# Closing steps of a sequence one pipeline step later, the last two sequences' interleaved over two PSUM banks, and the tail's dummy matmuls removed

## The chip, the cores and the metric

The kernel runs on one NeuronCore of a Trainium2 chip. The metric is the device time of one execution in microseconds (us). The engines are TensorE (PE; its weight loads are PEld), VectorE (DVE), ScalarE (ACT), GpSimd (POOL) and SyncE (SP, which issues most DMAs). Each has its own program and they meet at semaphores.

## The reference

One decoder layer on x of 8 sequences by 256 tokens by 256 channels, float32:

```python
x = x + retention(layernorm(x), wq, wk, wv, theta)          # decayed causal scores, no softmax
x = x + cross_attention(layernorm(x), ctx, ...)             # 16 heads of 16, causal softmax, biases
x = x + moe_ffn(layernorm(x), gate_w, w1, w2)               # 16 experts of hidden 1024, top 1
```

The feed-forward part sends each token to the expert with the largest gate logit. An expert takes its first 160 tokens in token order, so a sequence's slots depend on the counts of the sequences in front of it.

## The kernel before

The program has three stages. Retention runs first, on pairs of sequences, and ends with the cross-attention's projections of the first pair. The attention stage then runs all eight sequences b through one software pipeline, from about 80 us to 290 us. The expert stage is last: it reads the token rows back from a DRAM table `slots`, expert after expert, and is a stream of matmuls (lines 1207 and 1231).

The attention stage is written as a loop over steps T (`STEPS`), twelve to a sequence (`BANKS`). Every engine walks the same T and issues, in its own program order, whatever is due at that T. On PE a step holds, in this order: `scores` of sequence T//12 (a score tile in one of the banks 0, 1, 6, of which `maxima` on DVE takes the row maxima), `shifted` for the work of 15 steps earlier (transposed scores in bank 2 or 3, of which ACT takes the exponential, L558, and POOL the causal selection, L439), a piece of the next pair's projections (`project`, only while T is under 72), then the closing steps (`visit`), then every twelfth step `maxima_turned` (L1054), and every third step `weigh` (the product with the values, L1097, copied by ACT as oT). A step without the rest is 0.56 to 0.67 us of PE. An engine's program is strictly in order, so a wait holds everything that stands behind it.

`scores` waits until DVE has read the tile of three scores earlier (`s_max`). The first `scores` of a pair (T = 24, 48, 72) waits besides for the DMAs that stack the split q and k (`stack_in`); these are issued by SP after DVE's `split` of the pair's last k piece. `maxima_turned(b)` waits for all maxima of sequence b, and `maxima_rows` on DVE (L759, L760) turns its result into the rows that a DMA carries into q.

`visit(b, v)` is one closing step of sequence b. All of them before the change work in PSUM bank 5 (`pair`), each sequence after the other:

- v = 0 and SECOND (L1110): transposes of the two halves of the attention's output; DVE divides by the denominators (L769, L770), giving o_n
- v = 1 (L1116): transposes of o_n, copied by ACT (L570)
- v = 2 (L1122): product with wo; DVE adds the residual (L779), takes the statistics (L781 to L785); POOL forms the deviation (NORM, L444, L445); DVE normalises (APPLY, L789)
- v = 3 (L1129): transposes of x3n, copied by ACT; SP sends the rows to the output (L320)
- v = 4 (L1135): gate logits; DVE finds the expert (L798 to L807), ACT the softmax sum (L577)
- v = 5 (L1146 to L1149): running counts; DVE forms the slots (L815 to L821, `slot_ok`), POOL scatters the rows (L454)

`PE_VISITS`, `DVE_VISITS`, `ACT_VISITS` and `POOL_VISITS` say how many steps after T = 12(b+2)+3 each of them is due. So v = 2 of sequence b is issued at T = 12(b+2)+11, the last step of a twelve, and the v = 0 of b at 12(b+2)+7. PE's v = 0 of every sequence but the first waits for `slot_ok` of the one in front, because of bank 5.

`stay_warm(n)` (L894) is n dummy matmuls of ones into bank 7. Five of them stand in each of the eighteen steps T = 97 to 114, 15 to 35 ahead of each closing step of the last sequence (`WARM_VISITS`, 130 in all), and 120 behind them all.

Of the kernel before, what the change touches and what calls it, by code (L numbers as in the profile page):

```python
# [25 lines left out]
P = 128  # L26
B, S, D = 8, 256, 256
# [11 lines left out]
NU = H // U  # L39
# [5 lines left out]
VW = 32  # L45
# [15 lines left out]
def decoder_layer(nc, x, ctx_in, wq1, wk1, wv1, theta, wq, bq, wk, bk, wv, bv, wo, bo,  # L61
# [6 lines left out]
    with ExitStack() as stack:  # L68
# [4 lines left out]
            return stack.enter_context(nc.semaphore(name))  # L73

        bank = [stack.enter_context(nc.psum_tensor(f"bank{i}", [P, 512], F32))[:] for i in range(8)]
        pair = bank[5].rearrange("p (q c) -> p q c", q=2)

        SCORE_BANK = (bank[0], bank[1], bank[6])
        cst = sb("cst", [P, C_END])
        ident = cst[:, C_ID:C_ID + P]  # L80
# [102 lines left out]
        oT = sb("oT", [P, 2, NU, S])  # L183
# [49 lines left out]
        s_pe, s_max, m_pe, m_ok = sem("s_pe"), sem("s_max"), sem("m_pe"), sem("m_ok")  # L233
# [261 lines left out]
        def _(act):  # L495
# [7 lines left out]
            def copy(dst, src):  # L503
                return act.activation(dst, src, ACT.Copy)  # L504
# [60 lines left out]
                copy(oT[:, b % 2, u, :], bank[4][:, 0:S]).then_inc(ot_ok, 1)  # L565

            def visit(b, v):
                if v == 1:
                    act.wait_ge(e2_pe, b + 1)
                    copy(oT2[:].rearrange("p q k t -> p q (k t)"), pair[:, :, 0:D]).then_inc(oT2_ok, 1)  # L570
                if v == 3:
                    act.wait_ge(e4_pe, b + 1)
                    copy(x3T[:].rearrange("p q k t -> p q (k t)"), pair[:, :, 0:D]).then_inc(x3T_ok, 1)
                if v == 4:
                    act.wait_ge(hot_ok, b + 1)
                    for q in range(2):
                        act.activation(gexp[:, q, :], pair[:, q, 0:E], ACT.Exp, bias=gsm[:, 1, q:q + 1],  # L577
                                       accum_out=gsm[:, 2, q:q + 1]).then_inc(gexp_ok, 1)
# [6 lines left out]
            for T in STEPS:  # L585
                if sums_at(T - 1) is not None:
                    heads_out(*divmod(sums_at(T - 1), NU))
                if weighed_at(T):
                    b, k = weighed_at(T)
# [24 lines left out]
        def _(dve):  # L614
# [146 lines left out]
                                         op0=ALU.mult, op1=ALU.subtract).then_inc(m_ok, 1)  # L761

            def visit(b, v):
                r = b % 2
                if v in (0, SECOND):
                    q = int(v == SECOND)
                    dve.wait_ge(e1_pe, 2 * b + q + 1)
                    heads = bank[5].rearrange("p (h w) -> p h w", w=VW)
                    link(dve.reciprocal(rden[:, q, :].rearrange("p (h a) -> p h a", a=1), heads[:, :, DH:DH + 1]))  # L769
                    dve.tensor_tensor(o_n[:, q, :].rearrange("p (h w) -> p h w", w=DH), heads[:, :, 0:DH],  # L770
                                      rden[:, q, :].rearrange("p (h a) -> p h a", a=1).to_broadcast((P, H, DH)),
                                      ALU.mult).then_inc(on_ok, 1)
                if v == 2:
                    dve.wait_ge(e3_pe, b + 1)
                    if b >= 2:
                        dve.wait_ge(row_out[r], 16 * (b // 2))
                        dve.wait_ge(scattered[r], 32 * (b // 2))
                    dve.wait_ge(xb_ok, 2 * b + 2)
                    link(dve.tensor_tensor(rec[:, r, :, 0:D], pair[:, :, 0:D], xs[:, 2 * b:2 * b + 2, :], ALU.add))  # L779
                    for q in range(2):  # L780
                        dve.bn_stats(st3[:, q, :], rec[:, r, q, 0:D]).then_inc(dve_c, 1)  # L781
                    chain[0] += 2
                    dve.wait_ge(dve_c, chain[0])
                    dve.bn_aggr(rec[:, r, 0, D:D + 2], st3[:, 0, :])
                    dve.bn_aggr(rec[:, r, 1, D:D + 2], st3[:, 1, :]).then_inc(x3_ok, 1)  # L785
                if v == APPLY:
                    dve.wait_ge(rstd3, b + 1)
                    for q in range(2):
                        last = dve.tensor_scalar(x3n[:, q, :], rec[:, r, q, 0:D], rec[:, r, q, D:D + 1],  # L789
                                                 rec[:, r, q, D + 1:D + 2], ALU.subtract, ALU.mult)  # L790
                    last.then_inc(x3n_ok, 1)
                    dve.tensor_copy(rec[:, r, :, D + 3:REC].bitcast(U32),
                                    cst[:, C_TOK + 2 * b:C_TOK + 2 * b + 2].rearrange("p (q a) -> p q a", a=1))
                if v == 4:

                    dve.wait_ge(e5_pe, b + 1)
                    for q in range(2):
                        dve.max(top[:, q, :], pair[:, q, 0:E]).then_inc(dve_c, 1)  # L798
                    chain[0] += 2
                    dve.wait_ge(dve_c, chain[0])  # L800
                    for q in range(2):
                        dve.max_index(topi[:, q, :], top[:, q, :], pair[:, q, 0:E]).then_inc(dve_c, 1)
                    chain[0] += 2
                    dve.tensor_scalar(gsm[:, 1, :], top[:, :, 0], -1.0, None, ALU.mult)
                    dve.wait_ge(dve_c, chain[0])
                    link(dve.tensor_copy(gsm[:, 0, :], topi[:, :, 0]))
                    dve.tensor_tensor(hot[:], iota_e.rearrange("p (a e) -> p a e", a=1).to_broadcast((P, 2, E)),  # L807
                                      gsm[:, 0, :].rearrange("p (q a) -> p q a", a=1).to_broadcast((P, 2, E)),
                                      ALU.is_equal).then_inc(hot_ok, 1)
                if v == 5:  # L810

                    dve.wait_ge(e6_pe, b + 1)
                    dve.wait_ge(gexp_ok, 2 * b + 2)
                    dve.wait_ge(hot_ok, b + 1)
                    dve.reciprocal(rec[:, r, :, D + 2:D + 3], gsm[:, 2, :].rearrange("p (q a) -> p q a", a=1))  # L815
                    link(dve.tensor_tensor(ahead[:], pair[:, :, 32:32 + E], hot[:], ALU.mult))
                    link(dve.tensor_reduce(gsm[:, 3, :], ahead[:], AX, ALU.add))
                    dve.tensor_scalar(gsm[:, 4, :], gsm[:, 3, :], float(CAP), FAR, ALU.is_ge, ALU.mult)
                    link(dve.scalar_tensor_tensor(out=gsm[:, 5, :], in0=gsm[:, 0, :], scalar=float(CAP),
                                                  in1=gsm[:, 3, :], op0=ALU.mult, op1=ALU.add))  # L820
                    dve.tensor_tensor(slot_u[:, 2 * b:2 * b + 2], gsm[:, 4, :], gsm[:, 5, :], ALU.add  # L821
                                      ).then_inc(slot_ok, 1)
                    if b + 1 < B:

                        if b == 0:
                            dve.wait_ge(ones_ok, 2)
                        link(dve.tensor_tensor(ahead[:, 0, :], hot[:, 0, :], hot[:, 1, :], ALU.add))
                        dve.tensor_tensor(seen[:, (b + 1) % 2, :], seen[:, b % 2, :], ahead[:, 0, :], ALU.add
                                          ).then_inc(seen_ok, 1)
# [59 lines left out]
        def _(pe):  # L889
            def stay_warm(products):  # L890

                for _ in range(products):
                    pe.matmul(bank[7][:, 0:P], ones_b[:], ones_b[:], start=True, stop=True)  # L894
# [203 lines left out]
                last.then_inc(pv_pe, 1)  # L1098

            def visit(b, v):  # L1100
                if v in (0, SECOND):
                    q = int(v == SECOND)
                    if q == 0:
                        pe.wait_ge(ot_ok, NU * (b + 1))
                        if b >= 1:
                            pe.wait_ge(slot_ok, b)
                    else:
                        pe.wait_ge(on_ok, 2 * b + 1)
                    for u in range(NU):
                        last = pe.transpose(bank[5][:, u * P:(u + 1) * P], oT[:, b % 2, u, q * P:(q + 1) * P], ident)  # L1110
                    last.then_inc(e1_pe, 1)
                if v == 1:
                    pe.wait_ge(on_ok, 2 * b + 2)
# [57 lines left out]
            for T in STEPS:  # L1171
                if scored_at(T) and T >= EARLY:
                    b, k = scored_at(T)
                    scores(b, k // 3, k % 3)
                if B * BANKS < T < (B + 1) * BANKS + LEAD + PE_VISITS[0]:

                    pe.wait_ge(m_ok, B)
                    stay_warm(WARM_TAIL)
                if weighed_at(T):
                    b, k = weighed_at(T)  # L1180
                    shifted(b, k // 3, k % 3)
# [70 lines left out]
LEAD = 3  # L1252
FIRST_PROJECTED = PAIRS - 2
NORM, APPLY, SECOND = 6, 7, 8

PE_VISITS = {0: 4, SECOND: 5, 1: 6, 2: 8, 3: 12, 4: 13, 5: 15}
DVE_VISITS = {0: 4, SECOND: 5, 2: 8, APPLY: 9, 4: 13, 5: 15}
ACT_VISITS = {1: 6, 3: 11, 4: 14}
POOL_VISITS = {NORM: 9, 5: 18}
SP_VISITS = {3: 12}  # L1260

PIECES = (2, 4, 6, 8, 11, 13, 15, 18, 20, 22)
NEXT_ROWS = (12, 13, 14, 15)
# [2 lines left out]

WARM_START = 60
WARM_VISITS = {0: 15, SECOND: 20, 1: 15, 2: 15, 3: 35, 4: 15, 5: 15}
WARM_TAIL = 5
WARM_SLOTS = 120  # L1270
STEPS = range((B + 1) * BANKS + LEAD + max(POOL_VISITS.values()) + 1)

def scored_at(T):
# [15 lines left out]

def visits_at(T, visits):

    return [(b, v) for b in range(B) for v, late in visits.items() if T == (b + 2) * BANKS + LEAD + late]

def piece_at(T):
# [56 lines left out]
```

## Time and profile before

| | us |
|---|---|
| median of 3 runs | 474.69 (468.89, 474.69, 475.74) |
| profiled execution, device time | 464.78 |
| profiled execution, span from first to last instruction | 463.0 |
| PE busy | 412.9 (89%) |
| DVE busy | 234.8 (51%) |
| ACT busy | 149.0 (32%) |
| POOL busy | 159.9 (35%) |
| mean granted TensorE clock | 0.979 of full speed |

A share of busy time is a mean over stages of unlike limits. The chain that ended last gives PE 56% of the span, DVE 19%, DMA 10%. A timeline row has the start in us from the span's start, the time it takes in us, engine, line, operation, tiles, shape and count; in brackets the idle time of the engine before it and who ended it. A chain row has start, length and what.

### The profile page before, as it was taken

The page shows a single profiled execution, that of the slowest core. Times are in us where ns is not written, and L with a number is a line of the kernel's source. Part 1 is how long each engine was busy: PE and PEld are TensorE (multiplying, and loading weights), DVE is VectorE, ACT ScalarE, POOL GpSimd, SP SyncE. Part 2 cuts the span into 40 slices and gives each one's busy share as a digit, 9 for nine tenths or more (in the row PEclk, how much of TensorE's full clock was granted, in tenths as well). Part 3 has the DMA queues.
Part 4 walks back from the last instruction along what each step waited for, and adds up shares of the span by engine and source line. Part 5 has one row for each costly group of instructions (what it writes and reads, how often), then busy time and mean ns, then how long its engine had stood idle before and what let it go on. Part 6 is the DMA issues. An engine that isn't in the chain of part 4 may idle for free.

```text
span 463.0 us, 8780 instructions
## 1 busy us (share of the span) xinstructions
PE 412.9 (89%) x3463; PEld 348.3 (75%) x3482; DVE 234.8 (51%) x627; ACT 149.0 (32%) x309; POOL 159.9 (35%) x236
## 2 busy tenths in 40 slices
PE   6899989797997989997988887799999999899991
PEld 6798568445754776575666677799998999899990
DVE  4779566786669585979784433112111221112310
ACT  1211521253745365635465421012121221121210
POOL 3636641263447344554543521102211112111121
PEclk9999999989998899999999999899999999999997
DMA  7940164465015500470101106695766787656100
GB/s 239 325 113 1 46 177 102 177 168 155 3 48 159 160 26 27 113 203 29 49 18 33 44 21 205 210 373 189 253 219 219 248 299 245 230 205 220 27 16 10
DMA packets 53112, 64.83 MB, mean 140 GB/s; under 512 B 5212, under 2 KB 47981, under 8 KB 53072
## 3 DMA queue, kind: packets, MB, share of 16 engines
q1 hardware_dynamic: 50080, 60.09, 41.5%
q0 software_dynamic: 2304, 3.85, 2.6%
q8 instruction: 28, 0.46, 0.4%
q10 hardware_dynamic: 688, 0.33, 0.3%
q14 instruction: 12, 0.10, 0.1%
HBM read 42.87 MB, written 9.51 MB: 113 GB/s over the span
## 4 chain that ended last, share of the span: by engine, by line
PE 56%; DVE 19%; DMA 10%; issue 6%; POOL 4%; ACT 3%; SPq 2%; DVEq 0%; POOLq 0%; ACTq 0%
PE bank L1207 11%; PE bank L1231 10%; PE bank L1011 4%; DMA region_q<-slots 4%; DMA out_dram<-region_q 3%; PE bank L1122 3%; PE bank L1097 3%; PE bank L1017 2%; PE bank L933 2%; DVE mx L751 2%; PE bank L943 2%; PE bank L1110 2%; PE bank L1076 2%; DVE x3n L789 2%; PE bank L1042 2%
## 5 line engine op out<-in xcount | busy, mean ns | idle before, releaser
L485 POOL DMA_INDIRECT out_dram<-region_q x32 | 29.1, 910 | 137.4 <-DVE region_q L871 132.5
L439 POOL TENSOR_SCALAR_AFFINE_SELECT pT<-pT 128x256 f32<-128x256 f32 (+1 forms) x96 | 47.8, 511 | 54.2 <-ACT pT L558 53.4
L862 DVE TENSOR_SCALAR region_q<-region_q 80x256 f32<-80x256 f32 x32 | 11.7, 406 | 105.5 <-DMA region_q<-slots 104.1
L558 ACT ACTIVATE pT<-bank 128x512 f32<-128x512 f32 x96 | 55.4, 598 | 24.5 <-PE bank L1076 15.5
L504 ACT ACTIVATE region_q<-bank 128x320 f32<-128x320 f32 (+1 forms) x40 | 18.8, 469 | 104.3 <-PE bank L1231 63.6
L751 DVE TENSOR_REDUCE mx<-bank 128x2 f32<-128x512 f32 x64 | 42.6, 681 | 2.7 <-PE bank L1042 2.6
L1231 PE MATMUL bank<-region_q,region_k 128*128 128x160 f32 x256 | 36.4, 300 | 0.0
L1207 PE MATMUL bank<-region_q,region_k 128*128 128x160 f32 x256 | 36.1, 299 | 0.0
L1207 PEld LDWEIGHTS bank<-region_q,region_k 128*128 128x128 f32 x256 | 35.2, 190 | 0.0
L1231 PEld LDWEIGHTS bank<-region_q,region_k 128*128 128x128 f32 x256 | 35.0, 190 | 0.0
L605 ACT ACTIVATE region_q<-bank 128x480 f32<-128x480 f32 (+1 forms) x32 | 16.1, 504 | 55.9 <-PE bank L1207 55.9
L894 PE MATMUL bank<-ones_b 128*128 128x128 bf16 x400 | 29.3, 231 | 1.4 <-POOL seen L368 1.4
L894 PEld LDWEIGHTS bank<-ones_b 128*128 128x128 bf16 x400 | 26.2, 105 | 2.9 <-POOL seen L368 1.4
L504 ACT ACTIVATE oT<-bank 128x256 f32<-128x256 f32 (+1 forms) x40 | 16.9, 424 | 33.1 <-PE bank L1097 28.2
L1097 PE MATMUL bank<-pT,region_v 128*32 128x128 f32 (+1 forms) x512 | 27.4, 332 | 0.0
L747 DVE TENSOR_REDUCE mx<-bank 128x4 f32<-128x512 f32 x32 | 21.7, 679 | 6.6 <-PE bank L1033 6.4
L1042 PE MATMUL bank<-region_k,region_q 96*128 96x256 bf16 x128 | 25.0, 277 | 0.0
L1076 PE MATMUL bank<-region_q,region_k 98*128 98x256 bf16 x128 | 25.0, 276 | 0.0
L430 POOL TENSOR_TENSOR qk<-qk,parts 128x512 f32<-128x512 f32 x16 | 20.0, 1248 | 8.8 <-ACT parts L550 8.8
L454 POOL DMA_INDIRECT slots<-rec,slot_u x16 | 16.5, 1031 | 17.8 <-DVE slot_u L821 13.3
L1097 PEld LDWEIGHTS bank<-pT,region_v 128*32 128x32 f32 x512 | 13.4, 109 | 12.0 <-issue 4.2
L1207 PE MATMUL bank<-region_q,region_w 128*128 128x160 f32 x128 | 19.8, 317 | 0.5 <-ACT region_q L504 0.5
(156 smaller groups left out, 845.1 us busy)
## 6 DMA issues: line engine op xcount, KB each, us to landing
region_k<-in_L_ffn_w_dram SPq DMA_DIRECT2D x16, 1024.0 KB, 7.5
region_w<-in_L_ffn_w_dram SPq DMA_DIRECT2D x8, 1024.0 KB, 7.7
region_v<-in_L_ffn_w_dram SPq DMA_DIRECT2D x8, 1024.0 KB, 6.6
region_q<-parts SPq DMA_DIRECT2D x48, 128.0 KB, 2.5
region_k<-parts SPq DMA_DIRECT2D x48, 128.0 KB, 2.4
slots<-blank SPq DMA_DIRECT2D x1, 2600.0 KB, 16.1
region_q<-slots SPq DMA_DIRECT2D x16, 162.5 KB, 2.5
xs<-in_x_dram SPq DMA_DIRECT2D x4, 512.0 KB, 5.6
```

Source lines behind the costliest of these rows:

```text
L439: pool.affine_select(out=view, in_=view, compare_op=ALU.is_ge, fill=0.0, base=0, pattern=[[0, heads], [1, P]], channel_multiplier=-1).then ...
L485: pool.indirect_dma_start(out=out_rows, out_offset=bass.IndirectOffsetOnAxis(ap=xd[:, e % 3, j, D + 3:REC].bitcast(U32), axis=0), in_=yo[: ...
L504: return act.activation(dst, src, ACT.Copy)
L558: act.activation(pT[:, n % 6, :], bank[2 + n % 2], ACT.Exp, scale=1.0 / D ** 0.5).then_inc(exp_ok, 1)
L747: dve.tensor_reduce(mx[:, b % 2, 0, U * u:U * u + U], SCORE_BANK[n % 3].rearrange("p (h k) -> p h k", h=U), AX, ALU.max).then_inc(s_max, 1)
L751: dve.tensor_reduce(mx[:, b % 2, 1, h:h + 2], SCORE_BANK[n % 3].rearrange("p (h k) -> p h k", h=2), AX, ALU.max).then_inc(s_max, 1)
L894: pe.matmul(bank[7][:, 0:P], ones_b[:], ones_b[:], start=True, stop=True)
L1042: last = pe.matmul(dst[:, i * S:(i + 1) * S], qst[0:KS, p % 2, h, o + P:o + S], kst[0:KS, p % 2, h, o:o + S], start=False, stop=(i == 1), ...
L1076: last = pe.matmul(dst[:, i * S:(i + 1) * S], kst[:, p % 2, h, o:o + P], qst[:, p % 2, h, o:o + S], start=True, stop=True)
L1097: last = pe.matmul(dst, lhs, rhs, start=(kt_ == 0), stop=(kt_ == 1), skip_group_check=True)
L1207: last = pe.matmul(bank[1 + f // 3][:, (f % 3) * CAP:(f % 3 + 1) * CAP], w1_s[e % WR][:, k, f * P:(f + 1) * P], xdT[:, k, :], start=(k == ...
L1231: last = pe.matmul(bank[4][:, k * CAP:(k + 1) * CAP], w2_s[e % WR][:, f, k * P:(k + 1) * P], hT[:, f, :], start=(f == 0), stop=(f == FT - ...
```

## The change

The closing steps' PE, DVE and ACT places v = 0, SECOND, 1, 2, APPLY and NORM move one step later for the sequences 0 to 5; v = 3, 4 and 5 stay, as SP's and the scatter's place do. The sequences 6 and 7 get a table of their own, `DRAIN`, the same for all engines. Sequence 7 uses bank 0, free once its maxima are taken, in place of bank 5, so its v = 0 no longer waits for the slots of sequence 6. The order on PE from T = 113 becomes v3(6), weigh, v4(6), v0(7), v5(6), SECOND(7), v1(7) and so on. The 90 dummies of T = 97 to 114 are gone; the 130 and the 120 stay. Waits that order the shared buffers are added; each names a step that stands earlier in the order.

```diff
+        def visit_bank(b):
+            return bank[0] if b == B - 1 else bank[5]
+        def pair_of(b):
+            return visit_bank(b).rearrange("p (q c) -> p q c", q=2)
...
                 if v == 1:
                     act.wait_ge(e2_pe, b + 1)
+                    if b >= 1:
+                        act.wait_ge(e3_pe, b)
...
                 if v == 3:
                     act.wait_ge(e4_pe, b + 1)
+                    if b >= 1:
+                        act.wait_ge(e5_pe, b)
...
                     dve.wait_ge(e1_pe, 2 * b + q + 1)
+                    if b >= 1:
+                        dve.wait_ge(e2_pe, b)
...
                     dve.wait_ge(rstd3, b + 1)
+                    if b >= 1:
+                        dve.wait_ge(e4_pe, b)
...
                     dve.wait_ge(e5_pe, b + 1)
+                    if b >= 1:
+                        dve.wait_ge(gexp_ok, 2 * b)
+                        dve.wait_ge(e6_pe, b)
...
-                        if b >= 1:
+                        if b == B - 1:
+                            pe.wait_ge(s_max, 3 * NU * B)
+                        elif b >= 1:
                             pe.wait_ge(slot_ok, b)
...
-                if B * BANKS < T < (B + 1) * BANKS + LEAD + PE_VISITS[0]:
-                    pe.wait_ge(m_ok, B)
-                    stay_warm(WARM_TAIL)
...
-PE_VISITS = {0: 4, SECOND: 5, 1: 6, 2: 8, 3: 12, 4: 13, 5: 15}
-DVE_VISITS = {0: 4, SECOND: 5, 2: 8, APPLY: 9, 4: 13, 5: 15}
-ACT_VISITS = {1: 6, 3: 11, 4: 14}
-POOL_VISITS = {NORM: 9, 5: 18}
+PE_VISITS = {0: 5, SECOND: 6, 1: 7, 2: 9, 3: 12, 4: 13, 5: 15}
+DVE_VISITS = {0: 5, SECOND: 6, 2: 9, APPLY: 10, 4: 13, 5: 15}
+ACT_VISITS = {1: 7, 3: 11, 4: 14}
+POOL_VISITS = {NORM: 10, 5: 18}
+DRAIN = {0: 4, SECOND: 6, 1: 8, 2: 10, NORM: 11, APPLY: 11, 3: 14, 4: 15, 5: 18}
...
-    return [(b, v) for b in range(B) for v, late in visits.items() if T == (b + 2) * BANKS + LEAD + late]
+    return [(b, v) for b in range(B) for v, late in visits.items()
+            if T == (b + 2) * BANKS + LEAD + (DRAIN[v] if b >= B - 2 else late)]
```

## Rows read from the trace of the kernel before

**Rows 1.** Head of the page: the span.
```profile
span 463.0 us, 8780 instructions
```

**Rows 2.** Waits of PE, 112 to 290 us: total us, times, longest.
```profile
PE bank L1110 <- DVE slot_u L821: 5.8, 7, 1.3
PE bank L1129 <- DVE x3n L789: 4.0, 4, 1.8
PE bank L1033 <- DMA region_k<-parts: 3.4, 3, 1.4
```

**Rows 3.** Timeline of PE, closing steps from the one v3 to the next.
```profile
212.44 0.61 PE L1129 MATMUL bank<-cst,x3n 128*128 128x128 f32 x4
...
218.88 0.63 PE L1110 MATMUL bank<-cst,oT 128*128 128x128 f32 x4 [1.26 <-DVE slot_u L821]
...
220.32 0.66 PE L1110 MATMUL bank<-cst,oT 128*128 128x128 f32 x4 [0.26 <-DVE o_n L770]
...
222.37 0.61 PE L1116 MATMUL bank<-cst,o_n 128*128 128x128 f32 x4
...
223.92 1.89 PE L1122 MATMUL bank<-wo_s,oT 128*128 128x256 f32 x8
225.65 0.38 PE L1054 MATMUL bank<-cst,mx 128*16 128x128 f32 x2
225.96 0.86 PE L1097 MATMUL bank<-pT,region_v 128*32 128x256 f32 x16
226.97 0.39 PE L1033 MATMUL bank<-region_k,region_q 96*128 96x128 bf16 x4 [0.16 <-issue]
...
230.94 0.66 PE L1129 MATMUL bank<-cst,x3n 128*128 128x128 f32 x4 [0.69 <-DVE x3n L789]
```

**Rows 4.** Timeline of DVE in the same period.
```profile
223.34 1.29 DVE L751 TENSOR_REDUCE mx<-bank 128x2 f32<-128x512 f32 x2 [0.31 <-PE bank L1042]
226.06 0.41 DVE L759 TENSOR_SCALAR mrow<-bank 16x256 bf16<-16x256 f32 x1 [1.43 <-PE bank L1054]
...
226.85 0.67 DVE L779 TENSOR_TENSOR rec<-bank,xs 128x512 f32<-128x512 f32 x1
...
229.75 1.13 DVE L789 TENSOR_SCALAR x3n<-rec 128x256 f32<-128x256 f32 x2 [0.59 <-POOL rec L445]
```

**Rows 5.** Timeline of PE around T = 72.
```profile
205.36 1.89 PE L1122 MATMUL bank<-wo_s,oT 128*128 128x256 f32 x8
...
209.33 0.39 PE L1033 MATMUL bank<-region_k,region_q 96*128 96x128 bf16 x4 [1.07 <-DMA region_k<-parts]
```

**Rows 6.** Timeline of PE around T = 48.
```profile
158.75 1.89 PE L1122 MATMUL bank<-wo_s,oT 128*128 128x256 f32 x8
...
162.64 0.39 PE L1033 MATMUL bank<-region_k,region_q 96*128 96x128 bf16 x4 [1.00 <-DMA region_k<-parts]
...
166.20 0.60 PE L1129 MATMUL bank<-cst,x3n 128*128 128x128 f32 x4
```

**Rows 7.** Timeline of PE, sequence 6's v4 to sequence 7's v1.
```profile
267.74 1.07 PE L1135 MATMUL bank<-gwT,x3T 128*128 128x16 f32 x8 [0.41 <-ACT x3T L504]
...
270.73 0.17 PE L1146 MATMUL bank<-hot,before_b 128*128 128x16 bf16 x1 [0.46 <-issue]
...
272.11 0.63 PE L1110 MATMUL bank<-cst,oT 128*128 128x128 f32 x4 [0.26 <-DVE slot_u L821]
...
273.69 0.61 PE L1110 MATMUL bank<-cst,oT 128*128 128x128 f32 x4
...
275.11 0.66 PE L1116 MATMUL bank<-cst,o_n 128*128 128x128 f32 x4
```

**Rows 8.** The chain that ended last: start, length, what.
```profile
272.74 1.12 PE bank L894 x20
```

**Rows 9.** Busy us by stretch: PE, PEld, DVE, ACT, POOL, then clock and DMA.
```profile
144.00:146.00 2.00, 0.42 (x1) 0.00 (x0) 1.93 (x11) 0.24 (x2) 1.40 (x2) 1.00 0.92 272
...
150.00:152.00 2.00, 2.00 (x7) 1.64 (x6) 1.26 (x4) 0.60 (x1) 1.27 (x2) 0.50 0.49 125
```

More of the change, by code:

```diff
@@ L75, in decoder_layer @@
         bank = [stack.enter_context(nc.psum_tensor(f"bank{i}", [P, 512], F32))[:] for i in range(8)]
-        pair = bank[5].rearrange("p (q c) -> p q c", q=2)
+        def visit_bank(b):
+            return bank[0] if b == B - 1 else bank[5]
+        def pair_of(b):
+            return visit_bank(b).rearrange("p (q c) -> p q c", q=2)
         SCORE_BANK = (bank[0], bank[1], bank[6])
@@ L567, in visit @@
             def visit(b, v):
+                pair = pair_of(b)
                 if v == 1:
                     act.wait_ge(e2_pe, b + 1)
+                    if b >= 1:
+                        act.wait_ge(e3_pe, b)
                     copy(oT2[:].rearrange("p q k t -> p q (k t)"), pair[:, :, 0:D]).then_inc(oT2_ok, 1)
@@ L763, in visit @@
             def visit(b, v):
-                r = b % 2
+                r, pair = b % 2, pair_of(b)
                 if v in (0, SECOND):
@@ L767, in visit @@
                     dve.wait_ge(e1_pe, 2 * b + q + 1)
-                    heads = bank[5].rearrange("p (h w) -> p h w", w=VW)
+                    if b >= 1:
+                        dve.wait_ge(e2_pe, b)
+                    heads = visit_bank(b).rearrange("p (h w) -> p h w", w=VW)
                     link(dve.reciprocal(rden[:, q, :].rearrange("p (h a) -> p h a", a=1), heads[:, :, DH:DH + 1]))
@@ L1100, in visit @@
             def visit(b, v):
+                pair = pair_of(b)
                 if v in (0, SECOND):
@@ L1109, in visit @@
                     for u in range(NU):
-                        last = pe.transpose(bank[5][:, u * P:(u + 1) * P], oT[:, b % 2, u, q * P:(q + 1) * P], ident)
+                        last = pe.transpose(visit_bank(b)[:, u * P:(u + 1) * P], oT[:, b % 2, u, q * P:(q + 1) * P], ident)
                     last.then_inc(e1_pe, 1)
@@ L1268 @@
 WARM_VISITS = {0: 15, SECOND: 20, 1: 15, 2: 15, 3: 35, 4: 15, 5: 15}
-WARM_TAIL = 5
 WARM_SLOTS = 120
-STEPS = range((B + 1) * BANKS + LEAD + max(POOL_VISITS.values()) + 1)
+STEPS = range((B + 1) * BANKS + LEAD + max(DRAIN.values()) + 3)
 def scored_at(T):
```

## The prediction

> **What bounds the kernel now.** I read the page first, then PE's waits over the attention stage, then the timelines of PE and DVE over one whole period of twelve steps, and last the chain. PE is busy for 412.9 us of the span [rows 1], but the attention stage isn't a plain stream of matmuls. PE waits there for three things in the main: for the slots of the sequence in front ahead of v0, for x3n ahead of v3, and for the stacking DMAs [rows 2]. In the periods without projections (T from 72 on) one period takes 230.94 - 212.44 = 18.50 us [rows 3]. The reader is to see that v0, SECOND, v1, v2 and v3 stand at 218.88, 220.32, 222.37, 223.92 and 230.94, and that the two long stretches, v3 to v0 (6.44) and v2 to v3 (7.02), both end in a wait for DVE. So a period is the length of a loop of dependent closing steps, with PE's other work laid in between. The times at which PE reaches v0 and v2 matter, since everything behind them in the loop moves with them.
>
> **The change part by part.**
>
> *v2 one step later.* At present v2 is the last piece of a twelve, ahead of the turned maxima, the weighing and the next twelve's first scores. It covers the wait for the last maxima: they are two reductions of 0.6 us from 223.34 [rows 4], done long before v2 ends. Moved, v2 stands behind them. From v1 on, PE has then: the step's scores and shifted scores (0.56), of which the last reduction starts 0.43 us after the scores' first product and takes 0.6; PE waits for it, so that the turning begins some 1.7 us behind v1. Turning is 0.31 (225.65 to 225.96), weighing with its issue gap and the mask's product 1.01 less 0.23 (225.96 to 226.97), then the next step's scores and shifted scores 0.67, all [rows 3]. The sum is 1.7 + 0.3 + 0.8 + 0.15 + 0.65 = 3.6 us from v1 to v2, where it is 223.92 - 222.37 = 1.55 now: 2.05 later.
>
> A part comes back. DVE's addition now waits behind the rows of the maxima and starts at 226.85, 2.93 us after v2's start. Moved, these rows are done before, and the addition starts when v2 does: 1.73 for v2 and about 0.2 for the semaphore. From the addition to v3 it is 230.94 - 226.85 = 4.09 in either case, x3n's 1.13 in it [rows 3, 4]. So v2 to v3 becomes 6.0 in place of 7.0: 1.0 back.
>
> *v0, SECOND and v1 one step later.* v0 is reached after one more step of scores, so that its wait of 1.26 [rows 3] is filled. But v0 can't start before the slots either way; they come about 0.3 sooner, because DVE's order ahead of v4 is shorter by one reduction (x3n stands after one more of them). v0 to v1 is 222.37 - 218.88 = 3.49 now. Moved, DVE has two reductions ahead of v0's division in place of one (+0.6), and PE has the weighing between v0 and SECOND and no longer between SECOND and v1; I make it 3.65. A wait filled at v0 is therefore worth 0.3 less 0.15 in the loop, and not 1.3. One period without projections comes to -0.3 + 0.15 + 2.05 - 1.0 = +0.9 us. There is one such in full. The next ends in T = 96, where no scores are left (0.45 less ahead of v2): +0.5.
>
> *v2 behind the DMA wait.* At T = 72 and T = 48 the first scores of a new pair wait for the stacking DMAs, and v2 of the sequences 3 and 1 is at present in front of that wait. Its chain to v3 runs while PE stands. Moved, it is behind. At T = 72 it starts at 209.33 + 0.67 = 210.0 in place of 205.36 [rows 5], 4.65 later; 1.0 comes back; v3 was at the end of its chain (212.44), so it moves by 3.6. At T = 48 it starts at 162.64 + 0.67 = 163.3 in place of 158.75 [rows 6]; v3 would be at 163.3 + 6.0 = 169.3 in place of 166.20, 3.1 later. There the DMAs should come up to 1 us earlier, because DVE's split of the last k piece no longer stands behind SECOND, which itself waits for a long product of PE at the lower clock [rows 9]. I take 2.1. At T = 72 DVE's split waits for PE's piece and that for ACT, at the same time as now, so I give nothing. The bounds of these two together are 0 (PE's own work is as long as now and another queue gives way) and 6.7; I take 5.7.
>
> *Periods with projections.* At T = 36 and 60 v2 is followed by two pieces of 1.7 us ahead of v3, which is more than x3n needs: nothing. The slot waits of v0 at T = 55 and 67, two of the seven of [rows 2] (0.8 on average, 1.3 at most), go; PE gains the first, I count 0.5. The second only makes PE arrive earlier at the DMA wait of T = 72. DVE, full from v2 to v5 here, loses 0.2 in order. The bounds are -1.6 and +1.
>
> *Tail dummies.* 20 dummies take 1.12 us [rows 8] and 15 in proportion 0.84; five take 0.28, and the 90 take 5.0 us of PE. They lie in waits of the loop of sequences 5 and 6, so taking them out is worth nothing by itself (bounds: 0, and -1 if some stand ahead of a ready v1 or v2). In their place the weighing is moved ahead of v2(6), and v0 to v1 stays as DVE's and PE's chain has it. Sequence 6's v4 comes out 0 to 0.4 later; I take 0.1, against 0.1 of gain ahead of it.
>
> *Last sequence in bank 0.* From v4(6) to v1(7) it is 275.11 - 267.74 = 7.37 now [rows 7]. After: v4 0.87 and 15 dummies 0.84 put v0(7) at 1.71, done at 2.16. v5(6) still waits for the softmax sums and stands where it is, at 270.73 - 267.74 = 2.99, 0.13 long; 20 dummies 1.12 put SECOND(7) at 4.25. DVE takes v5(6) at about 3.3 to 4.5, and SECOND(7)'s division after it. From SECOND to v1 it is 275.11 - 273.69 = 1.42, so v1(7) is at 5.7 [rows 7, 8]. The gain is 1.65 us (bounds 0.3, the slot wait alone, and 2.2). What is behind v1(7) has the same dummies and the same dependencies.
>
> *Added waits.* Each is for a step of the sequence in front that stands at least one closing step earlier in the order, and none is the last to come. *DMAs.* SP issues no more and no fewer; the output rows of sequence 6 go at T = 113 and are waited for only much later.
>
> **Sum.** +2.1 (T = 48) - 0.5 + 0.2 (T = 51 to 71) + 3.6 (T = 72) + 0.9 + 0.5 - 1.65 = +5.15, about +5.2 us. The expert stage moves as a whole. The profiled execution, 464.78 with a span of 463.0, would be 470.0. It was faster than all three timed runs, whose median is 474.69 and who spread over 6.9 us; on that median it is 479.9.
>
> **Rivals.**
>
> *The filled waits decide.* If PE's total work sets the attention stage after all, a moved v2 costs nothing and each filled slot wait is gained: 4.8 us of the 5.8 [rows 2] (sequence 6's stays, 1.0 at an estimate), and 1.65 at the end. That is 6.4 less, 468.3 on the median. For it: PE is busy 8 to 9 tenths there. Against it: v3 waits 0.69 for x3n in the period of [rows 3], and no later v2 can be hidden behind a v3 that already waits. It decides once x3n is ready before PE gets to v3.
>
> *Little moves.* The v2 cost at the pair changes is hidden by projections' slack and meets the tail's gain: +0.9 + 0.5 - 1.65 = -0.25, thus 474.4. For it: v3 at 166.20 waits for nothing now. Against: v3 at 212.44 is at its chain's end.
>
> *The clock.* After an idle stretch of PE (0.42 us busy in 144 to 146) the granted clock was 0.50, the 1.2 GHz level, at 150 to 152 [rows 9]; that stretch lasted some 6 us, so it cost up to 3. After the change PE idles about 2.4 us ahead of the scores of T = 72, over 1 us ahead of v3 in each period, and the tail has lost its dummies. One or two more such stretches give +3 to +6 on top: 483 to 486, 484.9 in the middle. Against it: waits of 1.3 us left the clock at full speed. The Trainium skill states in "TensorE: Matmul & The Clock Gate", section "What's actually happening", that half rate is the default and activity lifts it; by this rule the removal of 90 dummies works against the change, and by the trace, which shows full speed wherever they stand, it can't be told.
>
> **How the numbers follow.** The forecast (late v2, 477 to 483, with 479.9) has 0.50; the filled waits, 468.3, 0.20; little moves, 474.4, 0.12; the clock, 484.9, 0.18. A difference of 2% (9.5 us) is about what a measurement of this kernel can tell from no change. Faster than 465.2 needs the first rival and a spread in its favour: 0.05. Slower than 484.2 takes over half of the clock's case and the forecast's upper end: 0.17. The rest is 0.78. The range goes from 468.5 to 487, which leaves out half of the first rival and the end of the last. The likeliest case's own range is 475 to 484.
>
> **What would show it.** Right: v2 to v3 about 6.0 us and v1 to v2 about 3.6 in the period from T = 75; v2 directly behind the scores that waited for the DMA; v3(3) 5 us later than 212.44; v4(6) to v1(7) about 5.7. Wrong: v3 without a wait in every period, the slot waits gone and nothing in their place; or a clock under full speed at places where it is full now. The step that I hold least firmly is the pair of DMA waits, since an earlier split would pull them forward.

## The result and the profile after

| | before | after |
|---|---|---|
| median, us | 471.79 (465.63 to 475.74, 4 runs) | 488.92 (484.05 to 492.44, 4 runs) |
| ratio | | 1.043, 95% interval 1.024 to 1.062 |
| profiled execution, us (span) | 464.78 (463.0) | 490.71 (488.9) |
| mean granted clock in it | 0.979 | 0.942 |

The change made the kernel 4.3% slower. I had forecast 479.9 us, a range up to 487.0, and slower by more than 2% with a chance of 0.17. That forecast was +5.2 us on a median of 474.69; measured are +17.1 us between these medians, and about 20 us by the ratio. (In this table and below a ratio is taken over undisturbed runs alone, so it isn't always that of the medians.)

The head of the page after, then its slices, and below them the slices of the kernel before. PEclk is the granted clock in tenths of full speed.

```profile
span 488.9 us, 8643 instructions
...
PEclk9899999998998799998979697989999999999997
```

```profile
PEclk9999999989998899999999999899999999999997
```

The waits of PE between 112 and 310 to 315 us answer to [rows 2]. v0 (now L1129) waits less for slots, 2.0 for 5.8. The other two grew, x3n ahead of v3 (now L1148) from 4.0 to 9.5, the stacking DMAs from 3.4 to 7.9. Two waits ahead of the turned maxima (L1070), 3.2 and 3.1, are in this stretch the changed kernel's alone.

```profile
PE bank L1148 <- DVE x3n L802: 9.5, 5, 2.8
PE bank L1049 <- DMA region_k<-parts: 7.9, 3, 3.3
PE bank L1070 <- DVE mx L760: 3.2, 5, 0.9
PE bank L1070 <- issue: 3.1, 2, 1.5
PE bank L1049 <- issue: 2.3, 12, 0.3
PE bank L1165 <- ACT gexp L586: 2.1, 1, 2.1
PE bank L1129 <- DVE slot_u L837: 2.0, 2, 1.3
```

The timeline of PE for the period of [rows 3], from the one v3 to the next:

```profile
228.62 0.66 PE L1148 MATMUL bank<-cst,x3n 128*128 128x128 f32 x4 [1.25 <-DVE x3n L802]
...
236.65 0.63 PE L1129 MATMUL bank<-cst,oT 128*128 128x128 f32 x4 [0.71 <-DVE slot_u L837]
...
238.68 0.65 PE L1129 MATMUL bank<-cst,oT 128*128 128x128 f32 x4
...
240.14 0.65 PE L1135 MATMUL bank<-cst,o_n 128*128 128x128 f32 x4 [0.26 <-DVE o_n L781]
...
241.90 0.39 PE L1070 MATMUL bank<-cst,mx 128*16 128x128 f32 x2 [0.56 <-DVE mx L760]
242.22 0.86 PE L1113 MATMUL bank<-pT,region_v 128*32 128x256 f32 x16
243.24 0.39 PE L1049 MATMUL bank<-region_k,region_q 96*128 96x128 bf16 x4 [0.16 <-issue]
243.69 1.95 PE L1141 MATMUL bank<-wo_s,oT 128*128 128x256 f32 x8
...
249.55 0.66 PE L1148 MATMUL bank<-cst,x3n 128*128 128x128 f32 x4 [1.26 <-DVE x3n L802]
```

The order does what the prediction said: v0 to v1 3.49 (forecast 3.65), v1 to v2 3.55 (3.6, from 1.55), v2 to v3 5.86 (6.0, from 7.02). But the period is 20.93 us, not the 19.4 of my sum: v3 to v0 took 8.03 in place of 6.2. The windows of this and later stretches say why: the matmuls there ran in part at the lower clock. These are the low stretches; between them (225 to 230, 236 to 250, 260 to 270, 284 to 290 us) the clock is at 1.00. The last three numbers of a row are the granted clock, the DMA share and GB/s.

```profile
219.00:225.00 6.00, 4.36 (x21) 3.75 (x23) 0.94 (x2) 0.60 (x1) 0.63 (x1) 0.72 0.06 15
230.00:236.00 6.00, 5.61 (x52) 3.88 (x53) 3.59 (x17) 3.83 (x12) 1.99 (x4) 0.72 0.00 0
250.00:260.00 10.00, 9.53 (x84) 6.60 (x84) 6.96 (x26) 5.41 (x14) 2.99 (x7) 0.66 0.01 2
270.00:284.00 14.00, 11.22 (x85) 7.38 (x89) 4.79 (x24) 7.35 (x18) 5.85 (x11) 0.63 0.05 17
290.00:300.00 10.00, 9.21 (x90) 8.55 (x91) 4.11 (x24) 1.60 (x6) 1.33 (x2) 0.66 0.05 18
```

The kernel before had full speed in the same part of its tail:

```profile
256.00:273.00 17.00, 15.07 (x200) 11.52 (x198) 6.84 (x30) 6.87 (x17) 6.42 (x12) 1.00 0.09 30
273.00:290.00 17.00, 14.14 (x205) 13.30 (x203) 5.54 (x27) 1.81 (x6) 3.88 (x6) 1.00 0.46 154
```

And around T = 72, which answers to [rows 5]:

```profile
216.69 0.39 PE L1070 MATMUL bank<-cst,mx 128*16 128x128 f32 x2 [0.56 <-DVE mx L760]
...
217.00 0.86 PE L1113 MATMUL bank<-pT,region_v 128*32 128x256 f32 x16
...
220.64 0.48 PE L1049 MATMUL bank<-region_k,region_q 96*128 96x128 bf16 x4 [2.78 <-DMA region_k<-parts]
220.92 0.63 PE L1088 MATMUL bank<-region_q,region_k 98*128 98x128 bf16 x4
...
221.35 3.36 PE L1141 MATMUL bank<-wo_s,oT 128*128 128x256 f32 x8
```

v2 stands behind the stacking wait. PE, with v2's 1.9 us no longer ahead of it, idles from 217.9 to 220.6, and the matmuls that follow run in part at the lower clock: v2 takes 3.36 us for 1.89. The prediction had v3 of sequence 3 5 us later than 212.44. It came at 228.62, 16.2 later, so most of the profile's 25.9 us had been lost by then, ahead of the last periods and the tail.

### The profile page after: what moved, and what is told of

It reads as the page before. It is cut to its first block, busy times and chain, and to the rows that moved or that the text cites. A ratio compares the mean times of both kernels' runs of the same rounds, so it can differ in the third digit from the quotient of the medians.

```text
span 488.9 us, 8643 instructions
## 1 busy us (share of the span) xinstructions
PE 424.7 (87%) x3374; PEld 354.7 (73%) x3392; DVE 234.4 (48%) x627; ACT 150.9 (31%) x309; POOL 160.5 (33%) x236
## 4 chain that ended last, share of the span: by engine, by line
PE 52%; DVE 17%; DMA 11%; issue 7%; SPq 5%; POOL 4%; ACT 2%; POOLq 0%; DVEq 0%; ACTq 0%
PE bank L1222 9%; PE bank L1246 9%; SPq L311 4%; DMA out_dram<-region_q 4%; DMA region_q<-slots 4%; PE bank L1141 4%; PE bank L1113 3%; PE bank L1027 3%; PE bank L949 2%; PE bank L959 2%; DVE mx L760 2%; DMA region_k<-parts 2%; PE bank L1154 2%; PE bank L1129 2%; POOL out_dram L489 1%
## 5 line engine op out<-in xcount | busy, mean ns | idle before, releaser
L1113 PE MATMUL bank<-pT,region_v 128*32 128x128 f32 (+1 forms) x512 | 30.1, 356 | 0.0
L1092 PE MATMUL bank<-region_q,region_k 98*128 98x256 bf16 x128 | 26.6, 294 | 0.0
L1058 PE MATMUL bank<-region_k,region_q 96*128 96x256 bf16 x128 | 26.3, 289 | 0.0
L910 PE MATMUL bank<-ones_b 128*128 128x128 bf16 x310 | 22.7, 242 | 1.4 <-POOL seen L372 1.4
L910 PEld LDWEIGHTS bank<-ones_b 128*128 128x128 bf16 x310 | 21.8, 112 | 1.6 <-POOL seen L372 1.4
L1049 PE MATMUL bank<-region_k,region_q 96*128 96x128 bf16 x128 | 13.3, 229 | 10.3 <-DMA region_k<-parts 7.9
```

Source lines behind the costliest of these rows:

```text
L1058: last = pe.matmul(dst[:, i * S:(i + 1) * S], qst[0:KS, p % 2, h, o + P:o + S], kst[0:KS, p % 2, h, o:o + S], start=False, stop=(i == 1), ...
L1092: last = pe.matmul(dst[:, i * S:(i + 1) * S], kst[:, p % 2, h, o:o + P], qst[:, p % 2, h, o:o + S], start=True, stop=True)
L1113: last = pe.matmul(dst, lhs, rhs, start=(kt_ == 0), stop=(kt_ == 1), skip_group_check=True)
```

## The experiments

Two theories stood after the comparison. A: the order costs it, above all the late v2. B: the granted clock costs it, above all in a tail without its dummies. Both turned out to hold a part, so the later runs size them. Medians of the kernel before in the four sessions were 470.77, 468.13, 469.95 and 470.09 us; each run was compared with that of its own session. The changed kernel's 488.92 is from a session before these, so a difference between its median and a run's is rougher than the ratios.

| run | median, us | ratio, 95% interval |
|---|---|---|
| early_tables | 471.82 | 1.010 (1.004 to 1.017) |
| late_only | 485.02 | 1.043 (1.030 to 1.056) |
| after_tail_dummies | 482.22 | 1.026 (1.005 to 1.047) |
| v2_back | 470.22 | 1.011 (0.999 to 1.022) |
| v2_first | 483.68 | 1.035 (1.028 to 1.042) |
| after_warm_wait | 485.26 | 1.040 (1.033 to 1.047) |
| last_two_only | 466.75 | 0.995 (0.990 to 0.999) |
| before_no_tail | 478.62 | 1.025 (1.018 to 1.033) |
| pe_v2_early | 480.07 | 1.027 (1.019 to 1.036) |
| v2_behind_turning | 484.71 | 1.043 (1.034 to 1.051) |
| best_try | 469.09 | 1.000 (0.994 to 1.005) |
| after_waits_filled | 477.98 | 1.016 (1.012 to 1.020) |

### The late steps or the tail

**early_tables**, the changed kernel with the old tables for the sequences 0 to 5:

```diff
-PE_VISITS = {0: 5, SECOND: 6, 1: 7, 2: 9, 3: 12, 4: 13, 5: 15}
+PE_VISITS = {0: 4, SECOND: 5, 1: 6, 2: 8, 3: 12, 4: 13, 5: 15}
...
```

(and the same for DVE, ACT and POOL.)

> The changed kernel with the old places of the closing steps for the sequences 0 to 5; bank 0 and the drain's order for the last two and the missing tail dummies stay. Theory A (the late steps cost it): by the two profiles v3 of sequence 5 is 21.2 us late of 25.9 in all, so this should give most of it back: 469 to 475 where the changed kernel is at 489. Theory B (the tail without dummies runs at the lower clock, and this decides): still 482 or more. Both profiles together leave 3 to 5 us for the tail, so A's middle is 473.

471.82 us: the ratio falls from 1.043 to 1.010, so 3.3 of the 4.3 points are back. A held.

**late_only**, the kernel before with the late tables for the sequences 0 to 5:

```diff
-PE_VISITS = {0: 4, SECOND: 5, 1: 6, 2: 8, 3: 12, 4: 13, 5: 15}
+PE_VISITS = {0: 5, SECOND: 6, 1: 7, 2: 9, 3: 12, 4: 13, 5: 15}
...
+    (the sequences 6 and 7 by the old tables)
```

> The kernel before with the late places for the sequences 0 to 5 alone: bank 5 and the old order for the last two, and the tail dummies in. A: 14 to 20 us over the kernel before, 486 to 491. B: within 5 us of the kernel before. My prediction's own sum for this part alone was +6.8.

485.02 us, 4.3% more, just under what A expected. The late steps alone bring as much as the whole change, with all tail dummies in place. My sum for them, +6.8 us, was 1.4%.

**after_tail_dummies**, the changed kernel with the 90 dummies back:

```diff
+                if B * BANKS < T < 115:
+                    pe.wait_ge(m_ok, B)
+                    stay_warm(5)
```

> The changed kernel with its 90 tail dummies back in the steps T = 97 to 114. A: 1 to 5 us under the changed kernel, from the granted clock between T = 97 and 114 alone, 484 to 488. B: back to within 1% of the kernel before.

482.22 us, 6.7 under the changed kernel by the medians, more than the 1 to 5 that I gave it. By the ratio it is 1.7 points, and the intervals overlap.

**before_no_tail**, the kernel before without them (the same lines taken out, nothing else changed):

> The kernel before without its 90 tail dummies. My sum: nothing by itself; the granted clock of the stretch from T = 97 to 114 falls, 1 to 5 us more, the mean granted clock 0.005 to 0.015 lower. If the clock there costs nothing, the same as before.

478.62 us, 2.5% more; 10.5 us by the medians, where I had given 1 to 5. The profile has a mean clock of 0.946, and the windows of its tail:

```profile
258.00:276.00 18.00, 15.85 (x123) 10.14 (x123) 5.81 (x26) 9.09 (x21) 7.14 (x13) 0.62 0.05 16
276.00:296.00 20.00, 15.89 (x177) 13.85 (x170) 7.44 (x32) 2.81 (x9) 4.49 (x8) 0.83 0.17 51
```

PE's waits there are of the kinds that the kernel before has and none is over 1.8 us. The kernel before has 1.00 there, and the edit is the dummies alone. This price I had put at nothing. In the two profiles the stretch from v3(5) to v3(7) is 38.20 us for 32.71, 5.5 more; 6.0 of the rest was lost before v3(0), where the two kernels are the same. So the profiles place about half of the 10.5 us in the tail, and where the other half lies is not shown.

The parts don't add: 4.3% for the late steps, 2.5% for the dummies and -0.5% for the last two make 6.3%, and the whole change has 4.3%. early_tables holds the last two and the missing dummies together, and has 1.0% where these parts alone would give 2.0%. The traces agree: with the drain's order v3(5) to v3(7) is 34.91 us without dummies (early_tables) and 32.36 with them (last_two_only), 2.5 for the 5.5 above. That the late v2 and the missing dummies overlap too, because both act through the clock, is my reading and not shown.

### Which part of the late steps

**v2_back**, the changed kernel with v2, APPLY and NORM of the sequences 0 to 5 in their old steps:

```diff
-PE_VISITS = {0: 5, SECOND: 6, 1: 7, 2: 9, ...}
-DVE_VISITS = {0: 5, SECOND: 6, 2: 9, APPLY: 10, ...}
-POOL_VISITS = {NORM: 10, 5: 18}
+PE_VISITS = {0: 5, SECOND: 6, 1: 7, 2: 8, ...}
+DVE_VISITS = {0: 5, SECOND: 6, 2: 8, APPLY: 9, ...}
+POOL_VISITS = {NORM: 9, 5: 18}
```

> The changed kernel with v2, APPLY and NORM of the sequences 0 to 5 at their old places, v0, SECOND and v1 one step late as changed. If v2 behind the turned maxima and behind the stacking wait is the cause within A: 471 to 477, and v2 of the sequences 1 and 3 again ahead of the scores of T = 48 and 72. If v0 to v1 late is as much of it: 480 or more.

470.22 us, a ratio of 1.011 where early_tables has 1.010. Within these intervals v0, SECOND and v1 are late for nothing, and v2 with what hangs on it is the loss of the tables. In the profile its turning at T = 35 starts without a wait, behind v2:

```profile
129.34 1.88 PE L1027 MATMUL bank<-xT,wq_p 128*128 128x512 f32 x4
131.06 1.89 PE L1141 MATMUL bank<-wo_s,oT 128*128 128x256 f32 x8
132.79 0.38 PE L1070 MATMUL bank<-cst,mx 128*16 128x128 f32 x2
```

In the changed kernel the same turning, without v2 ahead of it, stands idle for 1.54 us. It goes to bank 7, and `pieces_read` makes it wait until ACT has copied the piece just computed there. The trace gives this wait as issue; that it is ACT's copy is read from the code, and from the same turning at T = 11 in the kernel before, where the trace names ACT:

```profile
129.51 1.88 PE L1027 MATMUL bank<-xT,wq_p 128*128 128x512 f32 x4
132.93 0.38 PE L1070 MATMUL bank<-cst,mx 128*16 128x128 f32 x2 [1.54 <-issue]
```

```profile
90.24 0.38 PE L1054 MATMUL bank<-cst,mx 128*16 128x128 f32 x2 [1.59 <-ACT parts L550]
```

**v2_first**, the changed kernel with PE's v2 at the head of its step, ahead of the scores:

```diff
+                for b, v in visits_at(T, PE_VISITS):
+                    if v == 2 and b < B - 2:
+                        visit(b, v)
                 if scored_at(T) and T >= EARLY:
```

> The changed kernel, all tables as changed, but PE issues v2 of the sequences 0 to 5 at the head of its step, ahead of the scores. It is then still behind the turned maxima and the weighing, but not behind the stacking wait nor 0.67 us of scores. Theory A1 (the stacking waits of T = 48 and 72 with the lower clock behind them are most of the loss): 474 to 479, and v2 of sequence 3 again in the wait. Theory A2 (the waits for the maxima and for ACT's copy of a piece ahead of the turning are as much): 480 to 484.

483.68 us, 5 under the changed kernel; A2. At T = 72 v2 ran in the stacking wait again and at full speed, and v3 still had to wait for x3n:

```profile
215.40 0.39 PE L1070 MATMUL bank<-cst,mx 128*16 128x128 f32 x2 [0.57 <-DVE mx L760]
215.71 0.86 PE L1113 MATMUL bank<-pT,region_v 128*32 128x256 f32 x16
216.50 1.99 PE L1141 MATMUL bank<-wo_s,oT 128*128 128x256 f32 x8
...
223.71 0.66 PE L1148 MATMUL bank<-cst,x3n 128*128 128x128 f32 x4 [1.62 <-DVE x3n L802]
```

v2 to v3 is 7.2 here, not 6.0: DVE's addition was still behind the reduction of T = 72's scores.

**pe_v2_early**, the changed kernel with PE's v2 alone in the old step:

```diff
-PE_VISITS = {0: 5, SECOND: 6, 1: 7, 2: 9, ...}
+PE_VISITS = {0: 5, SECOND: 6, 1: 7, 2: 8, ...}
```

> The changed kernel with v2 on PE alone back in its old step (DVE, POOL and ACT keep the late tables). If PE's place of v2 is the cause, behind the wait for the maxima, the weighing and the stacking wait: 470 to 476, as with all of v2's parts back (470.2). If the late place of DVE's addition and normalisation carries a part: 478 or more.

480.07 us: about half of the loss is back, and no more. The other half goes with the late tables of DVE and POOL. Its timeline at T = 72:

```profile
208.78 0.41 DVE L769 SCALAR_TENSOR_TENSOR mrow<-bank,mrow 16x256 bf16<-16x256 f32 x1
210.62 0.69 DVE L756 TENSOR_REDUCE mx<-bank 128x4 f32<-128x512 f32 x1 [1.43 <-PE bank L1049]
211.23 0.68 DVE L790 TENSOR_TENSOR rec<-bank,xs 128x512 f32<-128x512 f32 x1
```

v2's product lies ready, and the addition (L790) stands in DVE's order behind the maxima of the scores that wait for the stacking DMAs. So the late table can block twice, on PE and on DVE. In the changed kernel itself it is PE's product that comes last at T = 72: DVE's addition there (224.75) stood idle for 2.89 us until the product was done.

**v2_behind_turning**, the changed kernel with PE's v2 between the turning and the weighing:

```diff
                     maxima_turned(turned_at(T), T)
+                for b, v in visits_at(T + 1, PE_VISITS):
+                    if v == 2 and b < B - 2:
+                        visit(b, v)
                 if sums_at(T) is not None:
```

> The changed kernel with v2 on PE directly behind the turned maxima, ahead of the weighing. Between v2 back (470.2) and v2 at the head of the next step (483.7) there are the wait ahead of the turning, the turning and the weighing of 0.8. If the wait ahead of the turning, which v2 covered before (0.6 to 0.9 us five times, 1.5 twice), is what costs: 479 to 483. If being behind the weighing costs: 471 to 475.

484.71 us. Both bands missed: it is no better than v2 at the head of the next step. Its profile has the waits ahead of the turning as the changed kernel's does, 3.2 and 3.1 us, and more waiting for x3n, 10.2 for 9.5. My reading is that the 0.8 us of weighing count for nothing here, since DVE's late place holds v2's product anyway, and that the cover of the waits ahead of the turning is what is lost. No run had both this place and DVE's old one, so it is not shown.

### How much is clock, how much order

**after_warm_wait**, 45 dummies in the stacking waits of T = 48 and 72:

```diff
+                if T in (4 * BANKS, 6 * BANKS):
+                    pe.wait_ge(m_ok, turned[0])
+                    stay_warm(45)
```

> The changed kernel with 45 dummies (2.5 us) ahead of the scores of T = 48 and 72, in the time in which PE waits for the stacking DMAs. The order is untouched. If the lower clock behind these two waits costs what the two profiles let me think (v2 3.4 to 3.7 us for 1.9, two stretches): 3 to 5 us less than the changed kernel, 484 to 486, and v2 at 1.9 us there. If the order alone is the cost: 488 to 490.

485.26 us, 3.7 less by the medians, and a clock of 0.953 for 0.942 in the profile. v2 takes 1.95 us behind both waits. The intervals of the two ratios overlap, so this alone would not settle it.

**after_waits_filled**, dummies in all the open waits, the order untouched:

```diff
+    (as above, the 90 of the tail, and)
+                    elif b >= 3 and v == 3:
+                        pe.wait_ge(m_ok, turned[0])
+                        stay_warm(20)
...
+                    if turned_at(T) >= 6:
+                        pe.wait_ge(m_ok, turned[0])
+                        stay_warm(10)
```

> The changed kernel, its order untouched, with dummies in the waits that stood open: 45 ahead of the scores of T = 48 and 72, 20 ahead of v3 of the sequences 3 to 6, 10 ahead of the turning for the sequences 6 and 7, and the 90 of the tail. By the runs so far the order alone is worth 8 to 12 us at an equal granted clock, and the lower clock the other 6 to 9. So: mean granted clock 0.965 or more, and 478 to 483 with 2 to 3% over the kernel before. If the order costs only through the clock: within 1% of the kernel before.

477.98 us, 1.6% over the kernel before, with a mean clock of 0.973 in the profile. From 219 us to the end of the tail it is at full speed where the changed kernel fell to 0.63 to 0.72 five times:

```profile
219.00:225.00 6.00, 5.78 (x78) 5.10 (x72) 1.45 (x3) 0.98 (x2) 0.64 (x1) 1.00 0.23 56
230.00:245.00 15.00, 13.70 (x153) 10.38 (x155) 11.04 (x34) 8.44 (x20) 7.01 (x12) 1.00 0.07 22
245.00:270.00 25.00, 23.02 (x287) 17.57 (x291) 16.53 (x56) 12.60 (x29) 11.49 (x22) 1.00 0.10 34
270.00:295.00 25.00, 22.87 (x315) 18.77 (x308) 9.55 (x44) 10.19 (x26) 9.63 (x16) 1.00 0.09 30
```

The time from one v3 to the next shows the order's price period by period. late_only has no dummies in the open waits of the sequences 0 to 5, and still had full clock from 225 to 260 us:

| v3 to v3, us | before | late_only | after_waits_filled | after |
|---|---|---|---|---|
| sequence 0 to 1 (T = 48 in it) | 28.02 | 30.90 | 30.43 | 33.00 |
| 1 to 2 (T = 60 in it) | 22.70 | 24.10 | 24.09 | 24.10 |
| 2 to 3 (T = 72 in it) | 23.54 | 29.64 | 27.32 | 28.88 |
| 3 to 4 | 18.50 | 19.38 | 19.38 | 20.93 |
| 4 to 5 | 18.54 | 18.92 | 18.92 | 21.10 |

```profile
225.41 0.66 PE L1146 MATMUL bank<-cst,x3n 128*128 128x128 f32 x4 [0.95 <-DVE x3n L802]
...
244.79 0.66 PE L1146 MATMUL bank<-cst,x3n 128*128 128x128 f32 x4 [1.26 <-DVE x3n L802]
```

At full clock the full period is 19.38 us in both kernels, as my sum had it (19.4), so the changed kernel's other 1.55 are the clock's. Over these five rows after_waits_filled is 8.8 us longer than the kernel before; the first row has some low clock in all four. The uncovered turning at T = 35 lies ahead of them and adds 1.6 (from the turning at T = 23 to v3(0) it is 30.86 us in the changed kernel and 29.28 in v2_back), so the order comes to 10.4 us. The ratio says less, 1.6% or some 8 us, but it sets a mean clock of 0.975 against 0.968 of the kernel before in that session, and it holds the gain of the last two sequences.

So some 8 to 10 us are the order, and the rest of the 4.3% (20 us), some 10 to 12 us, is matmuls at the lower clock. The split is not sharp: a few dummies may themselves stand in the way.

### The last two sequences

**last_two_only**, the kernel before with bank 0 and the drain's order for the sequences 6 and 7:

```diff
+            return bank[0] if b == B - 1 else bank[5]
...
+            if T == (b + 2) * BANKS + LEAD + (DRAIN[v] if b >= B - 2 else late)]
```

> The kernel before with bank 0 and the drain's order for the last two sequences alone; the tail dummies stay. My sum for this part was -1.65: 0.4% under the kernel before at the same clock. A rival is that nothing moves, since PE idles more between and the clock falls: equal or up to 2 us more.

466.75 us for 468.13, ratio 0.995 with an interval that ends at 0.999. This part is a gain, of about half a per cent, though its runs also had the higher mean clock, 0.978 for 0.971. The timeline, beside [rows 7]:

```profile
270.00 0.66 PE L1148 MATMUL bank<-cst,x3n 128*128 128x128 f32 x4 [1.59 <-DVE x3n L802]
...
271.67 1.02 PE L1154 MATMUL bank<-gwT,x3T 128*128 128x16 f32 x8
272.53 1.00 PE L910 MATMUL bank<-ones_b 128*128 128x128 bf16 x15
273.37 0.61 PE L1129 MATMUL bank<-cst,oT 128*128 128x128 f32 x4
...
277.26 0.66 PE L1135 MATMUL bank<-cst,o_n 128*128 128x128 f32 x4
```

v4(6) to v1(7) is 277.26 - 271.67 = 5.59 us, for 7.37 before and 5.7 in the prediction.

**best_try**, v2_back with the 90 tail dummies:

> v0, SECOND and v1 late, v2 back, the last two sequences in two banks, and the tail dummies in. Without the dummies it was at 470.2. If the dummies hold the clock here as in the kernel before (10 us there): 462 to 467, 1 to 2% under the kernel before. If the interleaved last sequences no longer need them: 469 to 471.

469.09 us, equal to the kernel before; the gain of 1 to 2% did not come. By its ratio the dummies took 1.1 points off v2_back's, with overlapping intervals.

## Why the prediction was wrong

The direction was right, and so was the order of the closing steps; the size and the range were not: 488.9 for 479.9, with 487.0 as the upper bound. Two steps failed. The turning at T = 35 and 59 was put at nothing (item 4, 3.1 us), and the price of the lower clock, of open waits and missing dummies, was left out of the sum (items 3 and 5, together 10 to 12 us). The late steps alone, +6.8 us or 1.4% in the sum, measured 4.3% with every dummy in place (late_only, 3.0 to 5.6%).

1. **v2 one step later.** Right. v1 to v2 is 3.55 for my 3.6 and v2 to v3 5.86 for 6.0. The whole period at full clock is 19.38 for 19.4, and the next is 0.4 longer than before for my 0.5 (late_only). With v2 back in its step the loss of the tables is gone (v2_back).
2. **v0, SECOND and v1 late.** Right: v0 to v1 3.49 for 3.65, and these steps cost nothing in v2_back.
3. **v2 behind the DMA wait.** Right in kind. v2 starts behind the scores at T = 72 (221.35). I had said v2 to v3 would be 6.0 from there; it was 7.27 (228.62 - 221.35), as v2's matmuls ran in part at the lower clock. Held at full clock the stretch from v3(2) to v3(3) grew by 3.8 for my 3.6 (after_waits_filled), and in late_only, where v2 took 3.72 us, by 6.1. I had not seen that DVE's order puts the addition behind that wait too (pe_v2_early).
4. **Periods with projections: "nothing" at T = 36 and 60.** Failed. The step before, T = 35 and 59, holds a piece of 1.7 us, and the turning waits for ACT to copy it. v2 had covered this; uncovered it is 1.5 us each, 3.1 in all. The kernel before shows such a wait at its first turning, 1.59 us. My +5.2 for the order with this 3.1 is 8.3, and after_waits_filled measured 7.9 between the medians (477.98 and 470.09). That they come so near is partly luck: its mean clock was above that of the kernel before, and by the periods the late steps' order is 10.4 for my 6.8.
5. **Tail dummies: "worth nothing by itself (bounds: 0, and -1 ...)".** Failed. They are worth 2.5% in the kernel before (before_no_tail), less with the last two sequences interleaved (1.1 points from v2_back to best_try), and 1.7 points in the changed kernel (after_tail_dummies, a wide interval). The late steps' own waits, whose clock I also left out, have a price beside it: late_only has all dummies, and is at 0.67 from 216 to 225 us. I counted their 5.0 us of PE as cover and forgot what the cover is for: I gave the clock as a rival with 0.18 and left its price out of the sum, though removing 90 dummies was the very thing to change it. The rule that I cited there from the Trainium skill, "TensorE: Matmul & The Clock Gate", section "What's actually happening", is that half rate is the default and activity lifts it. The trace agrees, with 0.62 in 258 to 276 us of before_no_tail where the kernel before has 1.00.
6. **Last sequence in bank 0, -1.65.** The stretch was right (5.59 for 5.7). Part of it goes back ahead of it: from v0(6) to v3(6) it is 270.00 - 258.11 = 11.89 in last_two_only, and 266.40 - 255.60 = 10.80 before, 1.1 us longer where I had counted 0.1. v2(6) stands behind one more weighing. With 0.3 more between v3(6) and v4(6), the stretch from v3(5) to v3(7) gains only 0.35 (32.36 for 32.71), for the 1.65 forecast. The half per cent measured is more than that; 1.5 us of it lie behind v3(7) in the profiles, and their cause stays open.
7. **The rivals.** "The filled waits decide" fell: the slot waits went from 5.8 to 2.0 us and x3n's rose from 4.0 to 9.5. "Little moves" fell. "The clock" was right, on top of the forecast and larger: I had set +3 to +6 (whose middle is 484.4, not the 484.9 written there), and it is 10 to 12. The sum also stood on a base of 474.69, a median of three; with the fourth run it is 471.79, so the base alone brought the number 3 us nearer to what came.

## What to carry to other kernels

A piece of work that stands ahead of a wait is cover; before it is moved, ask on every engine what it covers there, and whether at its new place it stands behind that same wait (here PE's product and DVE's addition, each behind the DMA of the next pair). A dummy matmul's worth here is the clock of what comes after it: where a change removes dummies or opens waits on TensorE, put the price of the lower clock into the sum and not beside it. And a change made of three parts deserves three runs: here the one part that gained (0.5%) was hidden under two that lost.

## What the runs showed of the hardware that I had not expected

Most of the spread between executions of one and the same program goes with the mean granted clock. Over the 17 timed executions of the kernel before in one session, from 463.1 to 477.6 us, the time rises by some 4.1 us for each 0.01 that the mean clock is lower, and the scatter about that line is 1.2 us; without the four longest it is 3.0 us for each 0.01. And five dummies (0.28 us) per step, in a tail where no wait is over 1.8 us, went with full speed over 34 us (256 to 290) in the kernel before; without them, the only edit, the clock of that stretch fell to 0.62 and 0.83.
